# Maximum ahead of the inversion on VectorE, two value banks and GpSimd rounding of q in the local layer

## The chip, the cores and the metric

The kernel runs on the 8 cores of one Trainium2 chip. Each image of the batch of two is worked on by four cores: all four compute the first three layers of their image in full, and in the last layer each computes its own quarter of the tokens. No core waits for another. The metric is the device time of the slowest core in microseconds (us), and kernels are compared by the median of their runs. A tile is written as partitions x columns. TensorE is shown as two rows, PE for the matmuls and PEld for the loads of their stationary operand.

## What is computed

Four layers, each `x = x + attention(groupnorm(x))`, on x of (2, 32, 32, 768) in float32, with 12 heads of 64. Layer 0 is local: each query attends to a 7 x 7 window, four K/V heads are shared by three query heads each, and there is no bias. Layers 1 and 2 are dense over all 1024 tokens of an image, layer 1 with relative position terms. Layer 3 is dense with relative position terms again. Cut to what matters:

```python
x = x + _L0_conv_ref(_gn(x), L0_conv_w_qkv, L0_conv_w_out)            # 7 x 7 windows
x = x + _L1_conv_ref(_gn(x), ...)                                      # dense, rel_pos
x = x + _L2_conv_ref(_gn(x), ...)                                      # dense
x = x + _L3_conv_ref(_gn(x), ...)                                      # dense, rel_pos

# the attention of a layer, per head
attn = einsum('bqc,bkc->bqk', q * scale, k) + rel_h + rel_w
attn = softmax(attn, axis=-1)
out  = einsum('bqk,bkc->bqc', attn, v)
out  = out @ proj_w.T + proj_b
```

## The kernel before, in words

A float32 product is made of three fp32r products: each operand is split into a rounded part (high) and the rest (low), and high\*high, low\*high and high\*low are added up in one PSUM bank.

Each core runs one program per engine, written out by hand, and the engines keep in step by semaphores that count finished instructions. Each engine works through its own instructions in the order of the code; a wait holds back everything that stands behind it on that engine. `KINDS` gives the kind of a layer: 0 local, 1 dense (two layers), 2 quarter. A layer has a setup (norm, q, first K/V pair), a loop over tiles, and an output projection.

The loop is a software pipeline over steps s. A tile is 128 queries of one head: 96 tiles in kinds 0 and 1, 24 in kind 2. In step s the engines do, each in the order of its own loop:

- PE: `fill(s)` (a slice of the K and V projections of the next head pair, then `v_turn`, transposes that lay V out by keys), `score(s)` (L589 to L591, into bank `scb`), `turn(s - TURN)` (transposes of the scaled probabilities, L606, into `ptb`), and in every other step `values(s - VALUE)` (L631, into the one bank `pvb`).
- VectorE (DVE): `invert(s - 1)` (reciprocal of the row sum, L1117), `out_add` (L1136, adds the second half of a finished value bank to x), `fill(s)` (`k_read` L1050 and `v_read` L1058, the low parts of the new K and V), `reduce(s)` (negated row maximum, L1112), `low_parts(s - TURN)` (L1125).
- ScalarE (ACT): `out_read` (L838, first half of a finished value bank), its part of `fill(s)`, `set_high` (L828, rounds q of four tiles, in kind 2 of two, into `sa`), `high_parts(s - TURN)` (L868), `exponential(s)` (L875, with the row sum).
- GpSimd (POOL): `scale(s - 1)` (L1244, probabilities times the reciprocal), `set_low` (L1237, the rest of q into `sl`), `split_low` of weights (L1207).

What waits for what: `reduce(s)` for `score(s)`; `exponential(s)` for `reduce(s)`; `invert(s)` for `exponential(s)`; `scale(s)` for `invert(s)`; `turn(s)` for `scale(s)` and for `low_parts` of the tile that had its `ptb` bank before; `values` for `low_parts`, and, where a new group of tiles begins in `pvb`, for the `out_add` of the group before. `score(s)` waits for the exponential that frees its `scb` bank: four tiles back in kind 0, two in kind 1, one in kind 2. In kind 0 a tile has 384 keys (256 for the first and last of a head), TURN is 4 and VALUE 8; in the others a tile has 1024 keys, TURN is 2 and VALUE 4.

Two waits of `fill` matter below. In a dense layer the fill has a period of 16 steps: V products in steps 0 to 5, `v_turn` in 6 and 7, K products in 8 to 13. PE begins the K products of step 8 when `v_read` of step 7 is done (`v_done`), since they overwrite its bank. In the quarter layer the period is 4, and PE begins the V products of the next period when the second `k_read` pair of the period's last step is done (`k_low`).

Of the kernel before, what the change touches and what calls it, by code (L numbers as in the profile page):

```python
# [7 lines left out]
ALU = mybir.AluOpType  # L8
# [3 lines left out]
P = 128  # L12
# [9 lines left out]
D = 64  # L22
HEADS = C // D
PAIRS = HEADS // 2
# [19 lines left out]
HT = (QT, QT, OWN // P)  # L44
# [13 lines left out]

OUT_TILES = (4, 4, 2)
GN_HALVES = 2  # L60
GN_CH = CH // GN_HALVES
# [147 lines left out]
def build(nc, xT_in, wq_in, wk_in, wv_in, wo_in, params_in, rel_in, rel_own_in,  # L209
          onehot_in, mask_in, ident_in, ind_in, indT_in, own_in, x_mid, out):  # L210
    with ExitStack() as ctx:
# [73 lines left out]
        def score_of(kind, g, t):  # L285

            if kind == 0:
                return scb[:, g % 4, 0:P * len(key_tiles(0, t))]
            at = 2 * (g % SCORES[kind])
            return scb[:, at:at + 2, :].rearrange("p a b -> p (a b)")  # L290

        def prob_of(kind, g, t):
# [79 lines left out]
        def _(pe):  # L372
# [33 lines left out]
            def unit(u):  # L406
# [203 lines left out]
                def values(g):  # L610
                    p, t = divmod(g, HT[kind])
                    kv = kv_at(kind, p)
                    pe.wait_ge(S["low_done"], u.at("low_done", (g + 2) * BANKS[kind]))
                    if g % OUT_TILES[kind] == 0:
                        pe.wait_ge(S["o_dve"], u.at("o_dve", g // OUT_TILES[kind]))
                    if t == 0 and kv % 2 == 0:
# [5 lines left out]
                    for kt in range(key_tiles(kind, t)[0], key_tiles(kind, t + 1)[-1] + 1):  # L622
                        both = [i for i in range(2) if kt in key_tiles(kind, t + i)]
                        at = key_place(kind, t, kt) * P
                        for buf in (high, low):
                            flat = buf[:].rearrange("p a b -> p (a b)")
                            if len(both) == 2:
                                src = flat[:, base:base + 2 * width].rearrange("p (i w) -> p i w", i=2)[:, :, at:at + P]
                            else:
                                src = flat[:, base + both[0] * width + at:base + both[0] * width + at + P]  # L630
                            mm = pe.matmul(pvb[:, 0, col + both[0] * P:col + (both[-1] + 1) * P],  # L631
                                           vop[:, kv // 2 % 2, kt, kv % 2].rearrange("p a d -> p (a d)"), src,
                                           start=first, stop=True, skip_group_check=True)
                            first = False
# [61 lines left out]
        def _(act):  # L696
# [31 lines left out]
            def unit(u):  # L728
# [103 lines left out]
                def out_read(i):  # L832
# [4 lines left out]
                    act.wait_ge(S["value_ps"], u.at("value_ps", (i + 1) * OUT_TILES[kind] // 2))  # L837
                    act.activation(x[e * D:(e + 1) * D, n, 0, at:at + wide], pvb[0:D, 0, 0:wide],  # L838
                                   ACT.Copy).then_inc(S["o_act"], 1)
# [46 lines left out]

                for k in range(3):
                    set_high(k)
                for s in range(u.last_steps() + 1):
# [3 lines left out]
                    if kind < 2 and s in PAIR_STEP[kind]:  # L893
                        pair_high(PAIR_STEP[kind][s])
                    if u.set_at(s) is not None:
                        set_high(u.set_at(s))
# [35 lines left out]
        def _(dve):  # L932
# [81 lines left out]
            def unit(u):  # L1014
# [114 lines left out]
                def out_add(i):  # L1129
# [5 lines left out]
                    dve.wait_ge(S["o_act"], u.at("o_act", i + 1))  # L1135
                    dve.tensor_tensor(o, pvb[D:P, 0, 0:wide], o, ALU.add).then_inc(S["o_dve"], 1)  # L1136

# [7 lines left out]
                for s in range(u.last_steps() + 1):  # L1145
                    if kind < 2 and 0 <= s - (u.tiles + VALUE[kind] - 2) < 2:
                        pair_low(s - (u.tiles + VALUE[kind] - 2))
                    if 1 <= s <= u.tiles:
                        invert(s - 1)
                    if u.out_of(s - 1) is not None:  # L1150
                        out_add(u.out_of(s - 1))
                    fill(s)
                    if s < u.tiles:
                        reduce(s)
                    if 0 <= s - TURN[kind] < u.tiles:
# [47 lines left out]
        def _(pool):  # L1203
# [9 lines left out]
            def unit(u):  # L1213
# [15 lines left out]
                else:  # L1229
                    for place in range(splits - 2, splits):  # L1230
                        split_low(u, place)

                def set_low(k):
                    wide = PARTS[kind] * P
# [14 lines left out]
                for s in range(u.last_steps() + 1):  # L1249
                    if 1 <= s <= u.tiles:  # L1250
                        scale(s - 1)
                    if u.set_at(s) is not None:
                        set_low(u.set_at(s))
                    n, j = u.filling(s)
# [107 lines left out]
```

## Time and profile before

| what | us |
|---|---|
| median of 3 runs | 1774.32 (1773.35 to 1774.36) |
| the profiled execution, its own time | 1772.6 |
| its span on the slowest core (of 8: 1762.8 to 1770.8) | 1770.8 |
| PE busy | 1622.5 (92%) |
| PEld busy | 1361.3 (77%) |
| DVE, ACT, POOL busy | 1037.1 (59%), 926.0 (52%), 556.2 (31%) |

The span is the time from the first to the last instruction of that core; the execution's own time has 1.8 us more. The loop of the local layer runs from about 124 to 297 us, those of the dense layers from about 497 to 905 and 1047 to 1455, that of the quarter layer from about 1576 to 1749. A line of the view of groups reads: line, engine, operation, output<-inputs, shapes, count | busy us, mean ns of one | idle before. A line of the timeline reads: start, duration, engine, line, operation, and in brackets how long its engine was idle before it and what ended that. Matmul durations overlap, so the step from start to start is what counts on PE.

### The profile page before, as it was taken

How to read it: one execution, taken by the hardware profiler on the slowest of the kernel's cores; microseconds unless marked ns; L12 is line 12 of the kernel's file. 1: busy time of each engine (PE TensorE's matmuls, PEld its weight loads, DVE VectorE, ACT ScalarE, POOL GpSimd, SP SyncE). 2: the span in 40 equal slices, each digit the busy share in tenths (PEclk: the TensorE clock that was granted, in tenths of full speed). 3: DMA queues.
4: the chain of work that ended last, by engine and by line, in shares of the span. 5: the costliest groups of instructions: out<-in, count | busy, mean ns of one | idle time of the engine just before them, and what ended most of it. 6: DMA issues, size and time to landing. Idle time of an engine off the chain costs nothing.

```text
span 1770.8 us, 23969 instructions; the slowest of 8 cores (1762.8 to 1770.8 us)
## 1 busy us (share of the span) xinstructions
PE 1622.5 (92%) x9116; PEld 1361.3 (77%) x9116; DVE 1037.1 (59%) x1768; ACT 926.0 (52%) x1703; POOL 556.2 (31%) x483
## 2 busy tenths in 40 slices
PE   1898877979999999999997999999999999799997
PEld 1677776856378888888875878888888887578886
DVE  4227777442456667667865237666676774735553
ACT  1237776122366666667832246666666761345552
POOL 0135452211033343334421253333433422233321
PEclk9999999989999999999998999999999999889999
DMA  3410000411000000000023110000000002110001
GB/s 110 107 45 1 1 1 33 157 54 36 9 19 10 10 19 10 10 10 1 1 100 114 36 36 16 12 10 10 19 10 1 1 34 101 48 54 28 28 10 54
DMA packets 20913, 60.57 MB, mean 34 GB/s; under 512 B 2912, under 2 KB 3936, under 8 KB 20672
## 3 DMA queue, kind: packets, MB, share of 16 engines
q1 hardware_dynamic: 17648, 51.44, 9.7%
q10 hardware_dynamic: 3152, 7.61, 1.1%
q8 instruction: 73, 1.20, 0.3%
q14 instruction: 40, 0.33, 0.1%
HBM read 51.96 MB, written 7.08 MB: 33 GB/s over the span
## 4 chain that ended last, share of the span: by engine, by line
PE 73%; DVE 11%; ACT 7%; issue 5%; DMA 3%; POOL 1%; SPq 0%; ACTq 0%; DVEq 0%
PE pvb L631 11%; PE ptb L606 9%; PE pjb L412 5%; PE scb L589 5%; PE scb L591 5%; PE scb L590 5%; PE pjb L413 4%; PE pjb L414 4%; PE scb L412 3%; DVE negmax L1112 3%; PE scb L413 3%; PE scb L414 3%; ACT probs L875 3%; PE scb L665 3%; PE scb L666 2%
## 5 line engine op out<-in xcount | busy, mean ns | idle before, releaser
L1244 POOL TENSOR_SCALAR probs<-probs,rinv 128x1024 f32<-128x1024 f32 (+2 forms) x312 | 296.3, 950 | 607.1 <-DVE rinv L1117 606.9
L1112 DVE TENSOR_REDUCE negmax<-scb 128x1 f32<-128x1024 f32 (+2 forms) x312 | 312.8, 1003 | 192.8 <-PE scb L591 190.5
L868 ACT ACTIVATE high<-ptb 128x512 fp32r<-128x512 f32 (+2 forms) x528 | 279.5, 572 | 222.0 <-PE ptb L606 220.4
L1125 DVE TENSOR_TENSOR low<-ptb,high 128x512 fp32r<-128x512 f32 (+2 forms) x528 | 326.3, 651 | 19.8 <-ACT high L868 18.2
L875 ACT ACTIVATE probs<-scb,negmax 128x1024 f32<-128x1024 f32 (+2 forms) x312 | 295.3, 946 | 68.6 <-DVE negmax L1112 67.1
L1207 POOL TENSOR_TENSOR wlow<-wraw,whigh 128x768 fp32r<-128x768 f32 x82 | 150.9, 1840 | 517.5 <-ACT whigh L720 517.3
L606 PE MATMUL ptb<-ident,probs 128*128 128x128 f32 x1992 | 274.8, 276 | 25.1 <-DVE low L1125 25.1
L606 PEld LDWEIGHTS ptb<-ident,probs 128*128 128x128 f32 x1992 | 233.6, 141 | 68.3 <-issue 23.0
L631 PE MATMUL pvb<-high,vop 128*128 128x256 f32 (+1 forms) x1032 | 266.0, 294 | 18.6 <-DVE x L1136 10.4
L631 PE MATMUL pvb<-low,vop 128*128 128x256 f32 (+1 forms) x1032 | 255.0, 284 | 0.0
L589 PE MATMUL scb<-ma,sa 128*128 128x512 f32 (+2 forms) x528 | 211.6, 401 | 5.5 <-ACT probs L875 5.3
L631 PEld LDWEIGHTS pvb<-high,vop 128*128 128x128 f32 x1032 | 198.6, 192 | 23.3 <-issue 17.9
L591 PE MATMUL scb<-ml,sa 128*128 128x512 f32 (+2 forms) x528 | 202.3, 383 | 0.0
L590 PE MATMUL scb<-ma,sl 128*128 128x512 f32 (+2 forms) x528 | 201.5, 382 | 0.0
L631 PEld LDWEIGHTS pvb<-low,vop 128*128 128x128 f32 x1032 | 199.5, 193 | 0.0
L412 PE MATMUL pjb<-xh,whigh 128*128 128x512 f32 x348 | 146.2, 420 | 10.2 <-issue 6.1
L413 PE MATMUL pjb<-xl,whigh 128*128 128x512 f32 x348 | 139.0, 399 | 0.0
L414 PE MATMUL pjb<-xh,wlow 128*128 128x512 f32 x348 | 138.5, 398 | 0.0
L720 ACT ACTIVATE whigh<-wraw 128x768 fp32r<-128x768 f32 x82 | 68.9, 840 | 114.7 <-PE scb L667 76.9
L412 PE MATMUL scb<-xh,whigh 128*128 128x512 f32 x276 | 113.2, 410 | 9.5 <-DVE xl L987 5.9
L1237 POOL TENSOR_TENSOR sl<-x,sa 128x512 fp32r<-128x512 f32 (+1 forms) x84 | 101.2, 1209 | 61.7 <-ACT sa L828 61.7
L589 PEld LDWEIGHTS scb<-ma,sa 128*128 128x128 f32 x528 | 101.2, 192 | 22.6 <-issue 5.7
(135 smaller groups left out, 2399.0 us busy)
## 6 DMA issues: line engine op xcount, KB each, us to landing
wraw<-wq_in SPq DMA_DIRECT2D x24, 384.0 KB, 3.3
wraw<-wo_in SPq DMA_DIRECT2D x24, 384.0 KB, 4.0
wraw<-wk_in SPq DMA_DIRECT2D x20, 384.0 KB, 3.2
wraw<-wv_in SPq DMA_DIRECT2D x20, 384.0 KB, 3.2
x_mid<-x ACTq DMA_DIRECT2D x12, 512.0 KB, 4.9
probs<-x_mid SPq DMA_DIRECT2D x12, 512.0 KB, 3.8
x<-xT_in SPq DMA_DIRECT2D x6, 512.0 KB, 11.1
x<-mask_in SPq DMA_DIRECT2D x1, 3072.0 KB, 21.5
```

The source lines that it names most:

```text
L412: pe.matmul(bank, w_high, xh[:, c, cols], start=(c == 0), stop=False)
L413: pe.matmul(bank, w_high, xl[:, c, cols], start=False, stop=False)
L589: pe.matmul(psum, q_high, ma[:, kv % 3, keys], start=True, stop=False)
L590: pe.matmul(psum, q_low, ma[:, kv % 3, keys], start=False, stop=False)
L591: mm = pe.matmul(psum, q_high, ml[:, kv % 3, keys], start=False, stop=True)
L606: mm = pe.transpose(bank_of(kind, g, b, slice(at, at + P)), prob[:, i * P:(i + 1) * P], ident[:])
L631: mm = pe.matmul(pvb[:, 0, col + both[0] * P:col + (both[-1] + 1) * P], vop[:, kv // 2 % 2, kt, kv % 2].rearrange("p a d -> p (a d)"), src ...
L868: act.activation(split_of(high, kind, g, cols), bank_of(kind, g, b, cols), ACT.Copy).then_inc(S["high_done"], 1)
L875: act.activation(prob_of(kind, g, t), score_of(kind, g, t), ACT.Exp, bias=negmax[:, g % COLS:g % COLS + 1], accum_out=rsum[:, g % COLS:g % ...
L1112: dve.tensor_reduce(negmax[:, g % COLS:g % COLS + 1], score_of(kind, g, t), AX.X, ALU.max, negate=True).then_inc(S["max_done"], 1)
L1125: dve.tensor_tensor(split_of(low, kind, g, cols), bank_of(kind, g, b, cols), split_of(high, kind, g, cols).bitcast(F32), ALU.subtract) \
L1244: pool.tensor_scalar(prob, prob, rinv[:, g % COLS:g % COLS + 1], 1.0, ALU.mult, ALU.mult) \
```

## The change

Three edits. On VectorE, in all kinds of layers, `reduce(s)` goes from behind `fill(s)` to the head of the step, ahead of `invert(s - 1)`, `out_add` and `fill(s)`. In the local layer the groups of values from number 10 on alternate between `pvb` and `pjb` (free by then, since the K/V products of that layer's second pair are done), and PE waits there for the `out_add` of two groups back. And in the local layer `set_high` goes from ScalarE to GpSimd: three ahead of the loop, and then one every fourth step, right ahead of the `set_low` of the same tiles.

```diff
+OUT_BANKS0 = 10
+        def value_bank(kind, i):
+
+            return pjb if kind == 0 and i >= OUT_BANKS0 and i % 2 else pvb
...
 # PE, values(g)
+                    i = g // OUT_TILES[kind]
+                    bank = value_bank(kind, i)
                     if g % OUT_TILES[kind] == 0:
-                        pe.wait_ge(S["o_dve"], u.at("o_dve", g // OUT_TILES[kind]))
+                        two = kind == 0 and i > OUT_BANKS0
+                        pe.wait_ge(S["o_dve"], u.at("o_dve", i - 1 if two else i))
+                        if kind == 0 and i == OUT_BANKS0 + 1:
+                            pe.wait_ge(S["k_low"], u.at("k_low", 4 * KV[kind]))
...
-                            mm = pe.matmul(pvb[:, 0, col + both[0] * P:col + (both[-1] + 1) * P],
+                            mm = pe.matmul(bank[:, 0, col + both[0] * P:col + (both[-1] + 1) * P],
...
 # ScalarE
-                for k in range(3):
+                for k in range(3 if kind else 0):
                     set_high(k)
...
-                    if u.set_at(s) is not None:
+                    if kind and u.set_at(s) is not None:
                         set_high(u.set_at(s))
...
 # VectorE
+                    if s < u.tiles:
+                        reduce(s)
                     if 1 <= s <= u.tiles:
                         invert(s - 1)
                     if u.out_of(s - 1) is not None:
                         out_add(u.out_of(s - 1))
                     fill(s)
-                    if s < u.tiles:
-                        reduce(s)
                     if 0 <= s - TURN[kind] < u.tiles:
                         low_parts(s - TURN[kind])
...
 # GpSimd
+                def set_high(k):
+                    if k >= 3:
+                        pool.wait_ge(S["score_ps"], u.at("score_ps", (k - 2) * PARTS[kind]))
+                    wide = PARTS[kind] * P
+                    part = k * PARTS[kind] % HT[kind] * P
+                    pool.tensor_copy(sa[:, k % 3, 0:wide],
+                                     heads[:, head_at(kind, k * PARTS[kind] // HT[kind]), part:part + wide]) \
+                        .then_inc(S["s_high"], 1)
+
+                if kind == 0:
+                    pool.wait_ge(S["mask_in"], u.at("mask_in", 16))
+                    pool.wait_ge(S["q_act"], u.at("q_act", 2 * PAIRS))
+                    pool.wait_ge(S["q_dve"], u.at("q_dve", 2 * PAIRS))
+                    for k in range(3):
+                        set_high(k)
...
                     if u.set_at(s) is not None:
+                        if kind == 0:
+                            set_high(u.set_at(s))
                         set_low(u.set_at(s))
```

VectorE in the local layer, around one `out_add` (the row that reads `x<-pvb,x`), with what each row waits for in brackets. Before:

```order
L1125 TENSOR_TENSOR low<-ptb,high 128x384 [waits high_done]
L1117 RECIPROCAL rinv<-rsum 128x1 [waits exp_done]
L1136 TENSOR_TENSOR x<-pvb,x 64x512 [waits o_act]
L1112 TENSOR_REDUCE negmax<-scb 128x1 [waits score_ps]
L1125 TENSOR_TENSOR low<-ptb,high 128x256 [waits high_done]
```

And now:

```order
L1136 TENSOR_TENSOR low<-ptb,high 128x384 [waits high_done]
L1123 TENSOR_REDUCE negmax<-scb 128x1 [waits score_ps]
L1128 RECIPROCAL rinv<-rsum 128x1 [waits exp_done]
L1147 TENSOR_TENSOR x<-pvb,x 64x512 [waits o_act]
L1136 TENSOR_TENSOR low<-ptb,high 128x256 [waits high_done]
```

The maximum of a tile stood behind the inversion of the tile before it and behind the value add; now it stands ahead of both.

VectorE in a dense layer, step 7 of a fill period (`vop` is V laid out by keys, its row is the second `v_read`). Before:

```order
L1117 RECIPROCAL rinv<-rsum 128x1 [waits exp_done]
L1136 TENSOR_TENSOR x<-pvb,x 64x512 [waits o_act]
L1058 TENSOR_TENSOR vop<-pjb,vop 128x8x64 [waits v_high]
L1112 TENSOR_REDUCE negmax<-scb 128x1 [waits score_ps]
L1125 TENSOR_TENSOR low<-ptb,high 128x512 [waits high_done] x2
```

And now:

```order
L1123 TENSOR_REDUCE negmax<-scb 128x1 [waits score_ps]
L1128 RECIPROCAL rinv<-rsum 128x1 [waits exp_done]
L1147 TENSOR_TENSOR x<-pvb,x 64x512 [waits o_act]
L1069 TENSOR_TENSOR vop<-pjb,vop 128x8x64 [waits v_high]
L1136 TENSOR_TENSOR low<-ptb,high 128x512 [waits high_done] x2
```

The `v_read` now stands behind the maximum of its own step, and with it behind the wait for that step's scores; so do the `k_read` of steps 10 and 13.

GpSimd at the start of the local loop. Before:

```order
L1237 TENSOR_TENSOR sl<-x,sa 128x512 [waits s_high] x3
L1244 TENSOR_SCALAR probs<-probs,rinv 128x256 [waits recip_done]
L1244 TENSOR_SCALAR probs<-probs,rinv 128x384 [waits recip_done] x5
L1237 TENSOR_TENSOR sl<-x,sa 128x512 [waits s_high]
L1244 TENSOR_SCALAR probs<-probs,rinv 128x384 [waits recip_done]
```

And now:

```order
L1249 CAST sa<-x 128x512 [waits q_dve,q_act,mask_in]
L1249 CAST sa<-x 128x512 x2
L1264 TENSOR_TENSOR sl<-x,sa 128x512 [waits s_high] x3
L1271 TENSOR_SCALAR probs<-probs,rinv 128x256 [waits recip_done]
L1271 TENSOR_SCALAR probs<-probs,rinv 128x384 [waits recip_done] x5
L1249 CAST sa<-x 128x512 [waits score_ps]
L1264 TENSOR_TENSOR sl<-x,sa 128x512 [waits s_high]
```

Three casts now stand ahead of the first `set_low`, and one more ahead of each later one.

## Rows read from the trace of the kernel before

**Rows 1.** Stretches: start:end length, busy (x count), granted clock, DMA; first ScalarE's exponentials alone.
```profile
146.50:293.40 146.90, 52.98 (x164) 0.95 0.00 1
...
146.50:293.40 146.90, 121.37 (x802) 108.31 (x801) 108.25 (x274) 107.63 (x294) 71.90 (x104) 0.95 0.00 1
500.00:935.00 435.00, 427.14 (x2640) 373.20 (x2639) 300.24 (x460) 276.62 (x489) 158.31 (x130) 1.00 0.07 22
```

**Rows 2.** Groups of GpSimd's instructions in the local layer.
```profile
L1244 POOL TENSOR_SCALAR probs<-probs,rinv 128x384 f32<-128x384 f32 x72 | 42.1, 585 | 55.9 <-DVE rinv L1117 55.8
L1237 POOL TENSOR_TENSOR sl<-x,sa 128x512 fp32r<-128x512 f32 x24 | 30.6, 1280 | 2.1 <-ACT sa L828 2.1
```

**Rows 3.** Timeline, local layer, two tiles on VectorE and ScalarE.
```profile
203.81 0.58 ACT L875 ACTIVATE probs<-scb,negmax 128x384 f32<-128x384 f32 x1 [1.00 <-DVE negmax L1112]
...
204.51 0.16 DVE L1117 RECIPROCAL rinv<-rsum 128x1 f32<-128x1 f32 x1 [0.34 <-ACT probs L875]
204.59 0.54 DVE L1112 TENSOR_REDUCE negmax<-scb 128x1 f32<-128x384 f32 x1
...
205.23 0.58 ACT L875 ACTIVATE probs<-scb,negmax 128x384 f32<-128x384 f32 x1 [0.47 <-DVE negmax L1112]
```

**Rows 4.** Timeline, local layer, the first value products of two pairs of tiles.
```profile
203.27 0.30 PE L631 MATMUL pvb<-high,vop 128*128 128x128 f32 x1 [0.28 <-DVE x L1136]
...
205.88 0.30 PE L631 MATMUL pvb<-high,vop 128*128 128x128 f32 x1
```

**Rows 5.** Timeline, start of the local loop.
```profile
122.53 3.78 POOL L1237 TENSOR_TENSOR sl<-x,sa 128x512 fp32r<-128x512 f32 x3
...
123.86 0.39 PE L589 MATMUL scb<-ma,sa 128*128 128x256 f32 x1 [0.23 <-POOL sl L1237]
```

**Rows 6.** Timeline, first dense layer, steps 7 and 8.
```profile
524.06 0.69 DVE L1136 TENSOR_TENSOR x<-pvb,x 64x512 f32<-64x512 f32 x1 [0.32 <-ACT x L838]
524.17 0.40 PE L591 MATMUL scb<-ml,sa 128*128 128x512 f32 x1
...
524.79 0.69 DVE L1058 TENSOR_TENSOR vop<-pjb,vop 128x512 fp32r<-128x512 f32 x1
...
525.40 1.21 DVE L1112 TENSOR_REDUCE negmax<-scb 128x1 f32<-128x1024 f32 x1
525.53 0.50 PE L412 MATMUL pjb<-xh,whigh 128*128 128x512 f32 x1
...
526.53 1.28 DVE L1125 TENSOR_TENSOR low<-ptb,high 128x512 fp32r<-128x512 f32 x2
```

**Rows 7.** Timeline, first dense layer, steps 13 and 14.
```profile
551.78 1.53 DVE L1050 SCALAR_TENSOR_TENSOR ml<-pjb,par,ma 64x512 fp32r<-64x512 f32 x2 [2.08 <-ACT ma L747]
552.00 0.39 PE L591 MATMUL scb<-ml,sa 128*128 128x512 f32 x1
...
554.49 1.28 DVE L1125 TENSOR_TENSOR low<-ptb,high 128x512 fp32r<-128x512 f32 x2
...
555.32 1.16 PE L606 MATMUL ptb<-ident,probs 128*128 128x128 f32 x8 [0.68 <-DVE low L1125]
```

**Rows 8.** Timeline, first dense layer, an odd step late in the loop and its successor.
```profile
871.88 0.16 DVE L1117 RECIPROCAL rinv<-rsum 128x1 f32<-128x1 f32 x1 [0.29 <-ACT probs L875]
...
872.14 1.12 POOL L1244 TENSOR_SCALAR probs<-probs,rinv 128x1024 f32<-128x1024 f32 x1 [1.89 <-DVE rinv L1117]
...
872.70 1.22 DVE L1112 TENSOR_REDUCE negmax<-scb 128x1 f32<-128x1024 f32 x1 [0.65 <-PE scb L591]
...
874.76 1.07 PE L606 MATMUL ptb<-ident,probs 128*128 128x128 f32 x8
```

**Rows 9.** Timeline, quarter layer, last step of a fill period and the next period's first product.
```profile
1594.89 1.53 DVE L1050 SCALAR_TENSOR_TENSOR ml<-pjb,par,ma 64x512 fp32r<-64x512 f32 x2 [2.05 <-ACT ma L747]
...
1596.00 0.39 PE L591 MATMUL scb<-ml,sa 128*128 128x512 f32 x1
...
1597.02 0.47 PE L412 MATMUL pjb<-xh,whigh 128*128 128x512 f32 x1
```

More of the change, by code:

```diff
@@ L837, in out_read @@
                     act.wait_ge(S["value_ps"], u.at("value_ps", (i + 1) * OUT_TILES[kind] // 2))
-                    act.activation(x[e * D:(e + 1) * D, n, 0, at:at + wide], pvb[0:D, 0, 0:wide],
+                    act.activation(x[e * D:(e + 1) * D, n, 0, at:at + wide], value_bank(kind, i)[0:D, 0, 0:wide],
                                    ACT.Copy).then_inc(S["o_act"], 1)
@@ L1135, in out_add @@
                     dve.wait_ge(S["o_act"], u.at("o_act", i + 1))
-                    dve.tensor_tensor(o, pvb[D:P, 0, 0:wide], o, ALU.add).then_inc(S["o_dve"], 1)
+                    dve.tensor_tensor(o, value_bank(kind, i)[D:P, 0, 0:wide], o, ALU.add).then_inc(S["o_dve"], 1)
                 def pair_low(j):
```

## The prediction, made before the changed kernel ran

> **What bounds the kernel now.** I read the busy time by stretches first, since 92% of PE over the whole span hides two regimes. In the two dense loops PE is busy 427.14 of 435 us at a granted clock of 1.00 [rows 1]: nothing but PE's own work can be shortened there, and about 8 us of idle time per loop is all that another engine could give back. In the local loop PE is busy only 121.37 of 146.90 us at a clock of 0.95, with VectorE and ScalarE at 74% and 73% [rows 1]. The stretch holds 82 tiles (164 records, an exponential and a read of its sum for each), so a tile takes 1.79 us. The timeline tells why: an exponential starts at 203.81, the reciprocal that waits for it at 204.51, the next tile's maximum stands behind that reciprocal and starts at 204.59, and the next exponential at 205.23 [rows 3]. That is a ring of 1.42 us between two engines, although the maximum needs nothing of the exponential before it; where a value add stands ahead of the maximum, the ring is longer still. PE itself needs less: two full-width tiles, from one pair's first value product to the next pair's, take 2.61 us, 1.30 a tile [rows 4].
>
> **The change, local layer.** With the maximum first, it runs beside the exponential of the tile before, and the ring is gone. What is late next is one of four engines that are close together: PE at 1.30; GpSimd, which has 0.585 for the scaling and (1.28 + cast) / 4 for q [rows 2]; VectorE; ScalarE. No row shows the cast of 128x512. Its bounds are 0.585 (a one-input operation on 384 columns) and 1.28 (two inputs on 512 columns) [rows 2]; I take 0.78, the one-input row scaled to 512 columns, as the cast has one input. GpSimd then has 0.585 + 2.06 / 4 = 1.10 a tile, 1.23 at the upper bound: under PE's 1.30, so ScalarE's rounding is gone from its queue at no price in the loop. The covers are PE's four banks of scores and the three steps that lie between a scaling and its transposes. If they are not enough, a tile costs more than 1.30.
>
> The Trainium skill, "GPSIMD Engine Reference", section 4.1, holds one-input operations on GpSimd to be roughly line-rate and two-input ones about half as fast. The trace agrees in kind: 0.585 for 384 columns against 1.28 for 512 [rows 2]. By that sentence the lower price of the cast is the right one, and the sum is as it stands.
>
> I take 1.46 us a tile: between the 1.30 of PE and the present 1.79, nearer the old ring's 1.42 than PE's bound, since the K products of the second pair lie in this stretch as well and PE's rate is then the bound. The gain is 82 x (1.79 - 1.46) = 27 us; the bounds 1.30 and 1.60 give 40 and 16. The second value bank is part of it and has no term of its own: it keeps PE from waiting for the value add, which now comes after the maximum. The wait that it adds on the K of the second pair is met long before.
>
> At the start of the loop the change costs. The first three rounds of q ran on ScalarE, GpSimd began with the rest of them at 122.53, and the first score followed 1.33 us later [rows 5]. Now three casts stand ahead of it on GpSimd: 3 x 0.78 = 2.3 us later (1.8 to 3.9). Local layer: -27 + 2.3 = -25 us.
>
> **The change, dense layers.** Here PE is the bound, the earlier maximum buys nothing, and I ask what stands behind it now. VectorE waits for `score(s)` before it does the inversion, the value add and the fill of that step.
>
> First, step 7 of each fill period. The last score matmul starts at 524.17 and takes 0.40, so the maximum can start at 524.6. To the next instruction it takes 1.13 (525.40 to 526.53), the inversion 0.08 (204.51 to 204.59), the value add 0.73 (524.06 to 524.79) and `v_read` 0.69 [rows 3, 6]. It ends at 527.23 instead of 525.48, and PE's K products, which waited for it and started at 525.53, start at 527.28: 1.75 us lost, five times a layer. Queued behind them on PE are the next scores, so nothing of it comes back.
>
> Second, step 13. The two `k_read` started at 551.78, before the scores ended at 552.39; now the maximum goes from 552.43 to 553.56, the inversion to 553.64, the `k_read` (1.53 and a gap) to 555.20, and the low part starts there instead of at 554.49 [rows 7]. PE already waited 0.68 for that low part; it waits 0.71 longer, five times a layer.
>
> Third, odd steps with no fill behind them, eight a layer near its end. The maximum starts at 872.70; the inversion, at 871.88 before, now follows 1.13 later at 873.83, the scaling 0.26 after that (871.88 to 872.14) and lasts 1.12, so PE's transposes can start at 875.26 instead of 874.76 [rows 8]: 0.5. Where the step has a value add (four of the eight), the low part starts 1.13 + 0.08 + 0.73 = 1.94 after the maximum's start, and its transposes 0.83 later (554.49 to 555.32) [rows 7], 2.77 against 2.06 before: 0.7. Together 4 x 0.5 + 4 x 0.7 = 4.8.
>
> A dense layer loses 5 x 1.75 + 5 x 0.71 + 4.8 = 17.1 us; the second runs the same loop, so the two lose 34.2. Even steps lose nothing, as value products lie between.
>
> **The change, quarter layer.** The last step of a fill period has both `k_read` of the second half, which began at 1594.89, and PE's next products began at 1597.02, right behind its transposes. Now the maximum comes first, from 1596.43 (scores end at 1596.39) to 1597.56, then the inversion, then the `k_read` to 1599.17: PE starts at 1599.2, 2.2 us late [rows 9]. From the second period on a value add of 256 columns goes ahead as well; I price it at 0.45, by the 0.69 of 512 columns [rows 6]. Four such borders: 2.2 + 3 x 2.65 = 10.2 us.
>
> **Sum.** 34.2 + 10.2 - 25 = +19.7 us. The profiled execution took 1772.6 us, so 1792.3; the median of the runs lies 1.7 us above that execution, so **1794 us**.
>
> **Rivals.** (a) The change gains: the maximum that comes early also ends the waits that the dense loops have now. The place is PE's 7.9 us of idle time per loop; if all of it went and PE lost only half of what I count, because other engines use a stall to get ahead, the time would be 1774.3 - 25 - 15.8 + 22.2 = 1756. It decides as soon as the dense and quarter losses together fall under 25 us. Against it: PE's order is fixed, and the row that released it in each case is the very one that moves [rows 6 to 9]. Chance 0.08. (b) Most of the local gain fails to appear: ring gone, but GpSimd with its cast at the upper bound, or VectorE, holds a tile at 1.60. Then 1774.3 + 44.4 - 16 + 3.9 = 1807. For it: four engines within 20% of each other. Chance 0.12. (c) The stalls lower PE's clock. It stood at 0.95 in the stretch where PE was idle 17% of the time, and at 1.00 where it was idle 2% [rows 1]. The dense loops would be idle 5 to 6%; a share of the 0.05 in proportion, about a quarter, on 870 us is 10 us more: 1804. Chance 0.08. (d) Nothing happens, since no work of PE is shortened: the value products fill any gap in the local layer and the stalls elsewhere are equally hidden. Then 1774. Against it: PE is idle 17% of the local stretch [rows 1], and behind each stall stands work of PE itself. Chance 0.06. The Trainium skill, "Perfetto Trace Analysis", section "Identifying the Most-Contended Engine", would have the engine with the highest occupancy improved first; PE has it in every stretch and is not touched, so (d) is that page's reading. The trace goes against it in the local stretch.
>
> **How the numbers follow.** My forecast, as summed, has 0.66. Its bounds: -38 (1.30 a tile, cheap casts) to -12 (1.60, dear casts) in the local layer; 34.8 (without the third dense group) to 54 (with the clock) elsewhere. All at their best give 1771, all at their worst 1816; the range from 1777 to 1814 leaves out some of (a), (d) and the corners. A run of this kernel can tell some 0.2% from no change, 3.5 us. Faster by more: (a), 0.08. Within: (d), 0.06. Slower by more: the forecast, (b) and (c), 0.86.
>
> **What would show it.** In the changed profile: exponentials of the local layer 1.3 to 1.6 us apart, PE there over 90% busy; a new wait of PE's projection matmuls for `v_read` of about 2 us, ten times, and in the quarter layer for `k_read`, four times, over 2 us each; transposes that wait for the scaling at the end of the dense loops; dense loops some 17 us longer each. I am wrong if the dense loops keep their length, or if the local loop shrinks by over 40 us.

## The result, and the profile after

| | us |
|---|---|
| median before, on the same chip | 1773.84 |
| median after | 1810.8 (1809.92 to 1814.66) |
| ratio after / before, 95% interval | 1.0218 [1.0196, 1.0240] |
| span of the profiled execution, slowest core (of 8: 1797.6 to 1809.0) | 1809.0 |
| PE and PEld busy | 1637.2 (91%), 1367.3 (76%) |
| DVE, ACT and POOL busy | 1012.9 (56%), 910.0 (50%), 570.6 (32%) |

The change makes the kernel 37 us slower, inside the predicted range and 17 us beyond the predicted time. Runs in which a whole die ran at a lower clock are left out of all medians here; c2 below has one run among its three in which two cores were slowed so, hence its wide interval, and a ratio above 1 beside a median below that of the kernel before.

The loops, from the first exponential's start to the last one's, as medians of the eight cores, in us, and in brackets how much of each loop PE ran at half clock (1.2 of 2.4 GHz):

| | local | first dense | second dense | quarter |
|---|---|---|---|---|
| before | 166.3 (10.2) | 393.3 (0) | 393.4 (0) | 159.3 (6.8) |
| after | 139.2 (0.4) | 418.8 (13.7) | 418.7 (13.7) | 172.3 (13.7) |
| predicted difference | -27 | +17.1 | +17.1 | +10.2 |
| measured difference | -27.1 | +25.5 | +25.3 | +13.0 |

The slowest core of before and that of after differ by 38.2 us in span: -25.1 in the local loop, +25.5 and +25.6 in the dense loops, +12.9 in the quarter loop, +2.1 until the first exponential, and -2.8 in the setups and the end. Line numbers moved by 6 on PE (L412 is now L418, L606 is L612) and by 11 elsewhere (L1112 is L1123, L1117 is L1128, L1136 is L1147).

**By stretches** (columns as in [rows 1]): first the exponentials of the local loop alone, then all engines in that loop, in the first dense loop, in 3.4 us of it, and in the quarter loop.

```profile
146.50:270.40 123.90, 53.50 (x166) 0.99 0.00 1
...
146.50:270.40 123.90, 115.34 (x826) 106.71 (x825) 103.36 (x279) 99.51 (x281) 85.12 (x124) 0.99 0.00 1
476.00:895.00 419.00, 397.38 (x2441) 344.61 (x2439) 271.21 (x429) 267.27 (x478) 150.64 (x126) 0.98 0.03 9
503.40:506.80 3.40, 3.40 (x12) 2.67 (x11) 0.56 (x1) 0.00 (x0) 0.00 (x0) 0.51 0.00 0
1606.00:1778.00 172.00, 157.46 (x844) 133.82 (x842) 80.69 (x128) 87.47 (x156) 45.46 (x39) 0.96 0.06 19
```

In the local loop PE is busy 115.34 of 123.90 us, 93% against 83% in [rows 1], and the granted clock is 0.99 instead of 0.95. The 83 exponentials in it make 1.49 us a tile, where it was 1.79. In the dense loop PE is busy in 397.38 of 419.00 us, 21.6 us idle, and the granted clock has come down to 0.98. The fourth row is one of the places where: for 3.4 us PE is busy all the time at a clock of 0.51.

**The ring in the local layer** (timeline, as [rows 3]):

```profile
211.13 0.55 DVE L1123 TENSOR_REDUCE negmax<-scb 128x1 f32<-128x384 f32 x1
...
211.60 0.15 DVE L1128 RECIPROCAL rinv<-rsum 128x1 f32<-128x1 f32 x1
...
211.78 0.58 ACT L886 ACTIVATE probs<-scb,negmax 128x384 f32<-128x384 f32 x1 [0.20 <-DVE negmax L1123]
...
212.44 0.56 DVE L1123 TENSOR_REDUCE negmax<-scb 128x1 f32<-128x384 f32 x1 [0.24 <-PE scb L597]
...
213.37 0.58 ACT L886 ACTIVATE probs<-scb,negmax 128x384 f32<-128x384 f32 x1
```

A maximum starts at 211.13, ahead of the reciprocal and of the exponential that uses it (211.78). The next one, at 212.44, waits for PE's scores and for no exponential. The ring between VectorE and ScalarE is gone, and PE's scores are late next.

**GpSimd in the local layer** (groups, as [rows 2], then the timeline at the start, as [rows 5]):

```profile
L1271 POOL TENSOR_SCALAR probs<-probs,rinv 128x384 f32<-128x384 f32 x72 | 42.3, 590 | 35.0 <-DVE rinv L1128 34.6
L1264 POOL TENSOR_TENSOR sl<-x,sa 128x512 fp32r<-128x512 f32 x24 | 30.7, 1284 | 1.8
L1249 POOL CAST sa<-x 128x512 fp32r<-128x512 f32 x24 | 14.6, 615 | 0.0
```

```profile
122.20 1.73 POOL L1249 CAST sa<-x 128x512 fp32r<-128x512 f32 x3
123.89 2.50 POOL L1264 TENSOR_TENSOR sl<-x,sa 128x512 fp32r<-128x512 f32 x2
```

The cast takes 0.615 us. The three ahead of the loop hold the first `set_low` back from 122.20 to 123.89, 1.7 us. The first exponential starts 7.63 us after ScalarE's last piece of the V layout starts, and 5.54 before (medians of the cores).

**PE's waits in the first dense loop**, before and after (engine, tile, line, releaser: us in all, times, longest):

```profile
PE ptb L606 <- DVE low L1125: 3.4, 5, 0.7
PE pjb L412 <- ACT vt L752: 0.7, 1, 0.7
```

```profile
PE pjb L418 <- DVE vop L1069: 9.8, 5, 2.0
PE ptb L612 <- DVE low L1136: 9.6, 9, 1.4
PE ptb L612 <- POOL probs L1271: 1.4, 4, 0.4
```

4.1 us of waits became 20.8. The new ones are the waits for `v_read` (9.8 in five) and for the scaling (1.4 in four); those for low parts grew from 3.4 to 9.6.

**Step 7 of a fill period, and PE behind it** (timeline, as [rows 6]):

```profile
498.75 0.39 PE L597 MATMUL scb<-ml,sa 128*128 128x512 f32 x1
...
498.99 1.03 PE L612 MATMUL ptb<-ident,probs 128*128 128x128 f32 x8
499.18 1.23 DVE L1123 TENSOR_REDUCE negmax<-scb 128x1 f32<-128x1024 f32 x1 [1.65 <-PE scb L597]
...
500.32 0.15 DVE L1128 RECIPROCAL rinv<-rsum 128x1 f32<-128x1 f32 x1
500.51 0.69 DVE L1147 TENSOR_TENSOR x<-pvb,x 64x512 f32<-64x512 f32 x1
...
501.23 0.69 DVE L1069 TENSOR_TENSOR vop<-pjb,vop 128x512 fp32r<-128x512 f32 x1
...
501.98 0.50 PE L418 MATMUL pjb<-xh,whigh 128*128 128x512 f32 x1 [1.96 <-DVE vop L1069]
...
503.87 0.63 PE L596 MATMUL scb<-ma,sl 128*128 128x512 f32 x1
```

VectorE does the maximum, the inversion, the value add and only then `v_read` (501.23). PE is done with its transposes at 500.02 and begins the K products at 501.98, after 1.96 us idle. From 503.5 on its matmuls are longer: a score product lasts 0.63 us instead of 0.39, for 3.4 us; that is the stretch at a clock of 0.51 above.

**The border of a quarter period** (timeline, as [rows 9], third border; then PE's waits for it in the loop):

```profile
1688.37 1.23 DVE L1123 TENSOR_REDUCE negmax<-scb 128x1 f32<-128x1024 f32 x1 [5.12 <-PE scb L597]
...
1689.51 0.15 DVE L1128 RECIPROCAL rinv<-rsum 128x1 f32<-128x1 f32 x1
...
1689.69 0.43 DVE L1147 TENSOR_TENSOR x<-pvb,x 64x256 f32<-64x256 f32 x1
...
1690.15 1.53 DVE L1061 SCALAR_TENSOR_TENSOR ml<-pjb,par,ma 64x512 fp32r<-64x512 f32 x2
...
1691.74 0.79 PE L418 MATMUL pjb<-xh,whigh 128*128 128x512 f32 x1 [2.54 <-DVE ml L1061]
```

```profile
PE pjb L418 <- DVE ml L1061: 9.6, 4, 2.5
```

The `k_read` pair starts at 1690.15, behind the maximum, the inversion and the value add, and PE waits 2.4 us on average for it, four times.

### The profile page after: what moved, and what is told of

Its sections match the earlier page's. It is cut to its first block, busy times and chain, and to the rows that moved or that the text cites. A ratio compares the mean times of both kernels' runs of the same rounds, so it can differ in the third digit from the quotient of the medians.

```text
span 1809.0 us, 23970 instructions; the slowest of 8 cores (1797.6 to 1809.0 us)
## 1 busy us (share of the span) xinstructions
PE 1637.2 (91%) x9116; PEld 1367.3 (76%) x9116; DVE 1012.9 (56%) x1768; ACT 910.0 (50%) x1679; POOL 570.6 (32%) x507
## 4 chain that ended last, share of the span: by engine, by line
PE 77%; DVE 13%; issue 3%; DMA 3%; ACT 2%; POOL 1%; SPq 0%; DVEq 0%; ACTq 0%; POOLq 0%
PE pvb L642 12%; PE ptb L612 9%; PE scb L595 5%; PE scb L597 5%; PE scb L596 5%; PE pjb L418 5%; PE pjb L419 5%; PE pjb L420 5%; DVE negmax L1123 4%; PE scb L418 3%; PE scb L420 3%; PE scb L419 3%; PE scb L676 3%; PE scb L677 2%; PE scb L678 2%
## 5 line engine op out<-in xcount | busy, mean ns | idle before, releaser
L1123 DVE TENSOR_REDUCE negmax<-scb 128x1 f32<-128x1024 f32 (+2 forms) x312 | 313.8, 1006 | 420.2 <-PE scb L597 419.6
L1136 DVE TENSOR_TENSOR low<-ptb,high 128x512 fp32r<-128x512 f32 (+2 forms) x528 | 325.6, 650 | 20.5 <-ACT high L879 17.2
L612 PE MATMUL ptb<-ident,probs 128*128 128x128 f32 x1992 | 275.8, 276 | 33.4 <-DVE low L1136 28.6
L612 PEld LDWEIGHTS ptb<-ident,probs 128*128 128x128 f32 x1992 | 233.3, 142 | 80.7 <-issue 27.3
L642 PE MATMUL pvb<-high,vop 128*128 128x256 f32 (+1 forms) x983 | 251.2, 293 | 8.8 <-DVE low L1136 4.7
L642 PE MATMUL pvb<-low,vop 128*128 128x256 f32 (+1 forms) x983 | 240.1, 282 | 0.0
L642 PEld LDWEIGHTS pvb<-high,vop 128*128 128x128 f32 x983 | 187.7, 191 | 11.3 <-issue 5.6
L642 PEld LDWEIGHTS pvb<-low,vop 128*128 128x128 f32 x983 | 188.3, 192 | 0.0
L418 PE MATMUL pjb<-xh,whigh 128*128 128x512 f32 x348 | 150.4, 432 | 37.2 <-DVE vop L1069 19.6
L418 PE MATMUL scb<-xh,whigh 128*128 128x512 f32 x276 | 113.0, 409 | 7.4 <-DVE xl L998 3.8
L597 PEld LDWEIGHTS scb<-ml,sa 128*128 128x128 f32 x528 | 102.0, 193 | 18.6
```

Source lines behind the costliest of these rows:

```text
L418: pe.matmul(bank, w_high, xh[:, c, cols], start=(c == 0), stop=False)
L597: mm = pe.matmul(psum, q_high, ml[:, kv % 3, keys], start=False, stop=True)
L612: mm = pe.transpose(bank_of(kind, g, b, slice(at, at + P)), prob[:, i * P:(i + 1) * P], ident[:])
L642: mm = pe.matmul(bank[:, 0, col + both[0] * P:col + (both[-1] + 1) * P], vop[:, kv // 2 % 2, kt, kv % 2].rearrange("p a d -> p (a d)"), sr ...
L1123: dve.tensor_reduce(negmax[:, g % COLS:g % COLS + 1], score_of(kind, g, t), AX.X, ALU.max, negate=True).then_inc(S["max_done"], 1)
L1136: dve.tensor_tensor(split_of(low, kind, g, cols), bank_of(kind, g, b, cols), split_of(high, kind, g, cols).bitcast(F32), ALU.subtract) \
```

## The experiments

Each changes VectorE's order of the loop, or takes parts of the change alone. Loops are medians of the eight cores; ratios are to the kernel before on the same chip.

| | median us | ratio, 95% interval | local | dense (each) | quarter |
|---|---|---|---|---|---|
| a1 maximum first in the local layer alone | 1747.8 | 0.9856 [0.9816, 0.9896] | 141.2 | 393.4 | 157.9 |
| a2 inversion alone behind | 1758.1 | 0.9904 [0.9875, 0.9933] | 140.3 | 398.9 | 159.1 |
| a3 value add and fill behind | 1808.0 | 1.0186 [1.0152, 1.0220] | 141.4 | 414.2 | 174.2 |
| a4 `v_read` ahead | 1779.8 | 1.0033 [1.0015, 1.0051] | 140.2 | 401.4 | 172.4 |
| b1 maximum, nothing else | 1754.4 | 0.9897 [0.9880, 0.9913] | 150.3 | 393.5 | 159.3 |
| b2 maximum and two banks | 1750.3 | 0.9872 [0.9856, 0.9889] | 144.9 | 393.4 | 159.4 |
| b3 maximum and GpSimd's rounding | 1751.6 | 0.9883 [0.9867, 0.9900] | 147.8 | 393.5 | 157.8 |
| b4 a1, first three roundings on ScalarE | 1741.8 | 0.9823 [0.9809, 0.9838] | 138.9 | 393.6 | 157.0 |
| b5 the two other edits, old order | 1770.3 | 0.9984 [0.9965, 1.0004] | 164.5 | 393.3 | 157.8 |
| c1 fill ahead, inversion and value add behind | 1760.3 | 0.9942 [0.9912, 0.9972] | 141.5 | 399.2 | 157.8 |
| c2 maximum first in step 7 alone | 1770.8 | 1.0031 [0.9959, 1.0103] | 139.2 | 405.2 and 406.0 | 157.8 |

Two columns carry some of the clock. In all runs with `k_read` ahead of the maximum the quarter loop of a core is about 156.3, 158 or 159.3 us long as 0, 3.4 or 6.8 us of it are at half clock, so 157.8 against 159.3 is a matter of the clock; whether an edit has a part in that is not shown. In a1 the local loop is 138.9 to 139.1 us on the three cores with at most 0.1 us of it at half clock and 140.9 to 142.0 us on the five with 4.2 to 6.4.

### Is it the order in the dense and quarter layers? (a1)

```diff
-                    if s < u.tiles:
+                    if s < u.tiles and kind == 0:
                         reduce(s)
...
                     fill(s)
+                    if s < u.tiles and kind:
+                        reduce(s)
```

> The maximum first in the local layer only; dense and quarter layers with VectorE's old order; value banks and GpSimd's rounding as in the changed kernel. Theory M (the whole loss of 64 us sits in the order of the dense and quarter layers, and the local layer gains 26 us): dense loops back to 393 us, quarter loop to 159, median about 1748. Rival N (part of the loss comes from elsewhere, from the clock or from the casts on GpSimd): a median over 1760.

The dense loops are back at 393.4 us, the quarter loop at 157.9, and the kernel is 1.4% faster than before. All of the loss comes from the maximum's place in the dense and quarter layers, and all of the gain lies in the local layer.

### Which instruction behind the maximum costs what? (a2, a3, a4, c1)

In a2 the inversion alone goes behind the maximum in the dense and quarter layers:

```diff
-                    if 1 <= s <= u.tiles:
+                    if 1 <= s <= u.tiles and kind == 0:
                         invert(s - 1)
...
                     fill(s)
+                    if s < u.tiles and kind:
+                        reduce(s)
+                    if 1 <= s <= u.tiles and kind:
+                        invert(s - 1)
```

> Dense and quarter layers in the old order, but for the inversion, which goes behind the maximum; the value add and the fill stay ahead of both. Theory M: the scaling comes late where no fill and no value products lie between, 8 odd steps of 0.5 us and 5 steps 13 of 0.6 in each dense loop, so 400 us for a dense loop, 159 to 160 for the quarter loop, median about 1763. Rival I (the late inversion is most of the loss): dense loops of 410 or more, median 1785 or more.

PE's waits in its first dense loop:

```profile
PE ptb L612 <- POOL probs L1275: 9.4, 13, 1.3
```

5.6 us a dense loop, and nothing in the quarter layer. PE's waits are these 9.4 us in place of 4.1. The thirteen waits for the scaling are as many as the expectation had (eight odd steps and five steps 13), where the prediction had eight, and the five waits for low parts that the kernel before had are no longer in the list. No stretch of these loops is at half clock.

In a3 the inversion stays ahead, and the value add and the fill go behind:

```diff
+                    if 1 <= s <= u.tiles and kind:
+                        invert(s - 1)
                     if s < u.tiles:
                         reduce(s)
-                    if 1 <= s <= u.tiles:
+                    if 1 <= s <= u.tiles and kind == 0:
                         invert(s - 1)
                     if u.out_of(s - 1) is not None:
                         out_add(u.out_of(s - 1))
                     fill(s)
```

> Dense and quarter layers with the inversion ahead as before, but the value add and the fill behind the maximum. Theory M: PE's waits for v_read of about 2 us and for k_read stay, with the half-clock stretches: dense loops of 393 + 21 = 414, quarter loop 172, median about 1803. Rival I (the late inversion is most of the loss): dense loops under 400, median under 1775.

PE's waits in its first dense loop:

```profile
PE pjb L418 <- DVE vop L1069: 9.4, 5, 1.9
PE ptb L612 <- DVE low L1136: 9.0, 9, 1.3
```

With 9.4 and 9.0 us these are nearly the changed kernel's. The inversion's place is worth 4.6 us of a dense loop (418.8 - 414.2), and the half clock (10.2 us of a loop here, 13.7 there) is 1.7 us of that.

In a4, the changed kernel has `v_read` of the dense layers ahead of the maximum again; `fill` is split into its K and V parts:

```diff
+                    if kind == 1:
+                        fill(s, "v")
                     if s < u.tiles:
                         reduce(s)
...
-                    fill(s)
+                    fill(s, "k" if kind == 1 else "kv")
```

> The changed kernel, but in the dense layers v_read goes ahead of the maximum. Theory M with the clock falls caused by the 2 us waits alone: the five waits and all four half-clock stretches of a dense loop go, 393 + 8 = 402 us each, the quarter loop stays at 172, median about 1778. If the falls come from the other stalls as well: dense loops of 408 or so with half-clock stretches in them, median about 1791.

PE's waits in its first dense loop:

```profile
PE ptb L612 <- DVE low L1136: 9.6, 9, 1.4
PE ptb L612 <- POOL probs L1273: 1.4, 4, 0.4
```

Five `v_read` are worth 17.4 us a dense loop (418.8 - 401.4), though PE waits only 9.8 us for them. Half of the changed kernel's 13.7 us at half clock, 6.8, makes up all but 0.8 of the difference. The other waits stand as in the changed kernel to the tenth of a microsecond, 9.6 and 1.4, and there is no stretch at half clock. So the four stretches of the changed kernel don't come from those waits alone.

In c1 both reads of the fill stand ahead, the inversion and the value add behind:

```diff
+                    if kind:
+                        fill(s)
                     if s < u.tiles:
                         reduce(s)
                     if 1 <= s <= u.tiles:
                         invert(s - 1)
                     if u.out_of(s - 1) is not None:
                         out_add(u.out_of(s - 1))
-                    fill(s)
+                    if kind == 0:
+                        fill(s)
```

> The changed kernel, but in the dense and quarter layers the fill's reads (K and V) stand ahead of the maximum, and the inversion and the value add behind it. Theory: what cost the quarter layer its 13 us is k_read behind the maximum, so its loop is back at about 159 us; the dense loops are at about 400 us, as where the inversion alone stood behind the maximum (398.9), with no stretch at half clock; median about 1760. The rival, that the quarter loop is held by the value add or the inversion behind the maximum: its loop stays near 172 us, median about 1773.

The quarter loop is back at 157.8 us: what held it was the fill's reads behind the maximum, of which PE waited for `k_read` alone, and neither the value add nor the inversion. The dense loops are within 0.4 us of a2's, so the value add behind the maximum costs next to nothing there.

### Are the waits for v_read enough to lower the clock? (c2)

In the dense layers the maximum goes first in step 7 of each fill period, and nowhere else:

```diff
+                    first = kind == 0 or (kind == 1 and s % 16 == 7)
-                    if s < u.tiles:
+                    if s < u.tiles and first:
                         reduce(s)
...
                     fill(s)
+                    if s < u.tiles and not first:
+                        reduce(s)
```

> The local layer as in the changed kernel; in the dense layers the maximum goes first in step 7 of each fill period alone, so that only the second v_read stands behind it, and elsewhere and in the quarter layer the old order stands. Theory: the five waits of PE for v_read, near 2 us each, are enough by themselves for the stretches at half clock, in a loop that is otherwise full: each dense loop 393.4 + 9 to 10 for the waits + about 7 for four stretches at half clock = 409 to 411 us, quarter loop 159, median about 1780. The rival, that it takes the other waits as well: no stretch at half clock, each dense loop 402 to 403 us, median about 1766.

PE's waits in the first dense loop of the profile's core, and then the 3.4 us that begin 1.5 us after each of the five waits for `v_read` or, where the clock fell, with the fall (columns as in [rows 1]):

```profile
PE pjb L418 <- DVE vop L1069: 9.8, 5, 2.0
PE ptb L612 <- DVE low L1136: 4.0, 6, 0.7
```

```profile
501.60:505.00 3.40, 3.40 (x10) 2.62 (x9) 0.62 (x2) 0.00 (x0) 1.12 (x1) 0.50 0.00 0
576.00:579.40 3.40, 3.40 (x25) 3.08 (x24) 1.80 (x3) 1.37 (x3) 0.96 (x1) 1.00 0.00 0
647.90:651.30 3.40, 3.40 (x25) 3.11 (x24) 1.85 (x3) 1.41 (x3) 0.92 (x1) 1.00 0.02 5
719.80:723.20 3.40, 3.40 (x25) 3.09 (x24) 1.81 (x3) 1.37 (x3) 0.97 (x1) 1.00 0.00 0
791.70:795.10 3.40, 3.40 (x12) 2.71 (x11) 0.62 (x1) 0.00 (x0) 0.92 (x1) 0.50 0.02 5
```

Neither theory has it right. The same five waits of 2 us stand there, and the clock falls behind two of them on this core, one in its second loop; over all cores there are 1.4 a loop (23 in 16 loops) where the changed kernel has 3.8 (61 in 16). A loop with one fall is 405.1 us long and a loop with two 406.8: 1.7 us for each, half of the 3.4 us at half clock. So waits of 2 us can bring the clock down by themselves, in a loop that is otherwise about as full as before; the other waits alone (a4) do nothing. That the other waits are why there are 61 falls in the changed kernel is not shown: the waits for `v_read` also come at other times, 72 us apart here without a fall and 73 to 75 us there. The fall begins 0.2 to 1.6 us after the wait ends. What goes with it is the moment at which a wait comes: in each of the three runs that have these waits (the changed kernel, a3 and c2, 80 waits each), set against the times of the half-clock stretches on the same core, it separates without exception the waits that are followed by a fall from those that are not.

### What of the local gain is whose? (b1, b2, b3, b5)

b1 is the kernel before with the order of a1; b2 has that order and the two banks, with ScalarE rounding; b3 has that order and GpSimd's rounding, with one bank (`OUT_BANKS0` out of reach); b5 has the banks and GpSimd's rounding with the old order. Of their edits against the changed kernel, cut:

```diff
 # b3
-OUT_BANKS0 = 10
+OUT_BANKS0 = 1000
 # b5, all layers
-                    if s < u.tiles:
-                        reduce(s)
                     if 1 <= s <= u.tiles:
                         invert(s - 1)
...
                     fill(s)
+                    if s < u.tiles:
+                        reduce(s)
```

> The kernel before with one edit: the maximum first in the local layer. Theory R (the ring of maximum, exponential and inversion is what held the local loop; the two other edits are small): local loop about 147 of 166 us, median about 1755. Rival S (with the ring gone, ScalarE with its rounding of q or the one value bank holds a tile at 1.65 or more): loop over 155, median over 1763.

> Maximum first and the two value banks in the local layer, rounding of q on ScalarE. Theory R: loop about 144, median about 1752, 3 us under the maximum alone. Rival S with the bank as the holder: the loop falls to 141 here and not before; with ScalarE as the holder: no change against the maximum alone.

> Maximum first and GpSimd's rounding in the local layer, one value bank. Theory R: loop about 144, but its start 2 us later, median about 1754. Rival S with ScalarE as the holder: the loop falls to 141 here and not before.

> The two other edits without the maximum's: VectorE keeps the old order in all layers, the local layer has two value banks and GpSimd rounds q. The ring theory: the ring of exponential, inversion and maximum stays, so a second bank and a freer ScalarE save little of a tile; the first exponential comes 2 us later, as in the changed kernel; local loop about 158 us between first and last exponential (166.3 before), median about 1768, the dense and quarter loops as before (393 and 159). The rival, that the second bank and the moved rounding are what gains in the changed kernel and the maximum adds little: local loop about 145 us, median 1754 or less.

The maximum alone takes the local loop from 166.3 to 150.3 us. On top of it the banks give 5.3 us, the rounding 2.5, both together 9.0 (141.2 in a1; about 11 against a1's three cores at full clock). Without the maximum both together give 1.8 us, 6.5 less than the expectation had. The timeline of b5 in its local loop shows why (as [rows 3]):

```profile
202.88 0.58 ACT L886 ACTIVATE probs<-scb,negmax 128x384 f32<-128x384 f32 x1 [0.36 <-DVE negmax L1123]
...
203.59 0.16 DVE L1128 RECIPROCAL rinv<-rsum 128x1 f32<-128x1 f32 x1 [0.33 <-ACT probs L886]
203.67 0.54 DVE L1123 TENSOR_REDUCE negmax<-scb 128x1 f32<-128x384 f32 x1
...
204.30 0.58 ACT L886 ACTIVATE probs<-scb,negmax 128x384 f32<-128x384 f32 x1 [0.36 <-PE ptb L612]
```

An exponential starts at 202.88, the reciprocal at 203.59, the maximum right behind it at 203.67, the next exponential at 204.30: the same 1.42 us round as in [rows 3]. The relief of ScalarE and of PE ends in waiting for it.

### Can the gain be had without the price? (b4)

a1 with the three roundings ahead of the loop back on ScalarE, which is idle there:

```diff
 # ScalarE
-                for k in range(3 if kind else 0):
+                for k in range(3):
                     set_high(k)
 # GpSimd
-                if kind == 0:
-                    pool.wait_ge(S["mask_in"], u.at("mask_in", 16))
-                    pool.wait_ge(S["q_act"], u.at("q_act", 2 * PAIRS))
-                    pool.wait_ge(S["q_dve"], u.at("q_dve", 2 * PAIRS))
-                    for k in range(3):
-                        set_high(k)
```

> All three edits in the local layer alone, and the first three roundings of q back on ScalarE, the later ones on GpSimd. If the three casts ahead of the loop cost the 2 us by which its first exponential is later: that exponential returns to its old place, median about 1746, 2 us under the same kernel with them on GpSimd. If not: no difference.

The first exponential is again 5.54 us behind the V layout, the local loop is 138.9 us, and the median is 1741.8: 1.8% faster than the kernel before, the fastest that ran here. It gains 6 us on a1, and the 2.1 us of the later start explain a third of that. The local loop is 2.3 us shorter, but by the clock and not by the place of the rounding: seven cores have none of it at half clock and 138.2 to 139.2 us, as a1's three such cores have, and one has 4.5 us at half clock and 141.2. Whether fewer cores have such stretches because the loop starts earlier is not shown. The rest is within the intervals of the two.

## Why the prediction was right, and where it wasn't

**The local layer: right in mechanism, and in size with some luck.** Predicted -27 in the loop and 2.3 at its start; measured -27.1 and 2.1. PE is over 90% busy, as was said. A tile takes 1.49 us instead of the 1.46 that was chosen, so the 82 tiles that the sum counted gained 82 x 0.30, about 25; the loop's other tiles gave the rest. PE's own need was put too low at 1.30: in that stretch it is busy 115.34 us for 83 tiles, 1.39 each. The clock has a part too that the sum did not have: before, the loop is 165.0 us on the core with 1.1 us at half clock and 165.3 to 167.6 on the seven with 6.0 to 13.7, so some 1 to 2 us of the 27. The cast was put at 0.78 and is 0.615, near its lower bound of 0.585, so the three ahead of the loop cost 1.7 by themselves. The Trainium skill, "GPSIMD Engine Reference", section 4.1, holds GpSimd to be some two times slower than VectorE on two-input elementwise operations, and one-input operations to be roughly at line rate. The trace agrees: on 128x512 GpSimd's two-input subtraction takes 1.284 us and VectorE's two-input `v_read` (one operand from PSUM) 0.69, and GpSimd's one-input cast 0.615. The statement that the second bank has no term of its own stands as a sum, but b1 and b2 give it 5.3 of the 27 us (b3 to a1, beside GpSimd's rounding: 6.6).

**Dense layers: the waits right, the clock left out of the sum.** Predicted were 8.75 us of waits for `v_read` (9.8 measured: 1.96 each instead of 1.75), 3.55 + 2.8 for later low parts (6.2 measured, 9.6 against 3.4) and 2.0 for the late scaling (1.4 measured). The waits rose by 16.7 us, against 17.1 predicted. The loops grew by 25.4. **The mis-sized term** is the 17.1 us that "a dense layer loses": that sum had nothing for the clock, and measured 25.4. Four stretches of 3.4 us at half clock in most loops, at 1.7 us each by c2, make 6.8. The prediction had it as a rival, (c), with 10 us for both loops and a chance of 0.08; it came on top of the forecast and cost 13.6. The rival spread the loss evenly over the loop in proportion to the idle time. The rows show it otherwise: the clock falls all the way to half, right behind single waits of 2 us (all 61 falls of the dense loops), and not at all in a4, whose loop has 11 us of waits of at most 1.4 each. Some 2 us a loop are left that no row here names.

**Quarter layer: mechanism right, size short.** Predicted 2.2 + 3 x 2.65 = 10.2; the four waits are 9.6, the longest 2.54. The loop grew by 13.0. Again the clock is most of the rest: 13.7 us at half instead of 6.8, which is 3.4 us. PE's other waits there fell from 5.3 to 4.5 us, so about 1 us is left that no row names. In c1, with the fill's reads ahead of the maximum, all 13 are gone.

**The rivals.** (a), a gain in the dense layers: no idle time there was given back. The 7.9 us that it counted on belong to 500 to 935 us, while the loop ends at 894; in the loop itself PE was idle for 5.5. (b), GpSimd or VectorE holding the local tile: they are busy 85.12 and 103.36 of 123.90 us, PE 115.34. (c): came true beside the forecast. (d), nothing happens: the local stretch alone rules it out, with a1 and b4 1.4 and 1.8% faster though no work is taken from PE. The prediction took (d) from the Trainium skill, "Perfetto Trace Analysis", section "Identifying the Most-Contended Engine", going by PE's busy time. That section has the engine with the highest occupancy optimized first, and for TensorE it goes by MFU (the share of peak matmul throughput) and the busy share of the weight loads in place of the matmuls'. By the weight loads three engines are level in the local stretch: PEld is busy 108.31 of 146.90 us there, VectorE 108.25 and ScalarE 107.63 [rows 1]. So (d) was more than can be read into that section, and an order on VectorE alone (b1) gave 1.0%.

**Still open.** Why the clock falls behind one wait of 2 us and not behind the next one like it: in the traces it goes with the moment at which the wait comes (c2), but no run moved a wait in time alone, so what decides it is not shown.

## What to carry to other kernels

Moving a waiting instruction to the front of an in-order queue moves its wait in front of all that stood before it: list those instructions, and for each the engine that takes its result next and how long that engine has to spare. The same order gained 27 us where VectorE and ScalarE made a ring and lost 64 where PE was the bound, so choose it per stage. And where PE is full, price a wait of 2 us at more than itself: what follows may run at half clock.

## What the hardware showed that was not expected

In the changed kernel PE waits 80 times for `v_read` (five a loop, two loops, eight cores), near 2 us each, in loops where it is otherwise hardly idle. Behind 61 of the 80 stands a stretch of 3.4 us in which the granted clock is half. In a3 it is 46. Where nearly nothing but these 80 waits was added (c2), it is 23, and one of them always follows the first wait of a loop. Which of them are followed goes with the moments at which they come; that the other waits have a part in it is not shown. Waits of up to 1.4 us, thirteen in a loop and 11 us in all (a4), are followed by none. A wait of 2 us that is followed by such a stretch costs 3.7.

Two edits that are nearly worthless alone (b5, 1.8 us of the local loop) give 9.0 us beside a third (b1 to a1): a resource freed outside the ring that sets the pace shows nothing until the ring is opened.
